# Routing weights by DMA instead of by selection matmuls, in one core's four-layer kernel

## The chip, the core and the metric

The kernel runs on one core of one Trainium2 chip. The core has a matrix engine (PE) with a queue of its own for loading weights (PEld), a vector engine (DVE), a scalar engine (ACT) and a general engine (POOL); SP, a fifth sequencer, issues the transfers here. SBUF and PSUM are the two on-chip memories, both of 128 partitions; PSUM comes in banks of 128 x 512 words of 32 bits. The metric is the time of one launch in device microseconds.

## The reference, cut to what matters

The input is a sequence of 2,048 tokens of width 128. Four layers follow; each adds an attention-like part and a feed-forward part (FFN) to it, both on a normalised copy. The change touches three FFNs, each of them routed: a small matmul gives every token a score per expert, the best few experts get a weight, and the experts' outputs are summed with these weights.

```python
# layer 0: 16 experts of width 64, the best 4; layer 1 alike with the best 2 and a shared expert
g = jnp.einsum('th,ehi->tei', x, w1)
u = jnp.einsum('th,ehi->tei', x, w3)
act = jax.nn.silu(g) * u
expert_out = jnp.einsum('tei,eih->teh', act, w2)
out = jnp.einsum('teh,te->th', expert_out, scores)
...
# layer 2: 8 experts of width 256, the best 2
h = jax.nn.relu(jnp.einsum('nd,edh->enh', xf, W1) + b1[:, None, :])
y = jnp.einsum('enh,ehd->end', h, W2) + b2[:, None, :]
out = jnp.einsum('end,ne->nd', y, comb)
```

All of it is float32 with most entries of `scores` and `comb` zero. The kernel computes every expert for every token and multiplies the hidden values by the weight before the second matmul.

## The kernel before, in words

The tokens lie in four chunks of 512. Inside the FFNs the hidden units are on the partitions and the tokens of a chunk in the free dimension, 128 hidden units at a time: a block. The first FFN has 8 blocks per chunk (two experts of 64 units each), the second 9 (eight, and the shared expert as block 8, called plain), the third 16 (two blocks per expert). Float32 accuracy comes from splitting each operand into a high part, rounded to 'fp32r', and a low part, the rest: `mm3` (lines 767 to 769) is three matmuls per product. Weights arrive in pieces in a staging buffer STG and POOL splits them (lines 2349, 2350).

Each engine runs its own program; there is no scheduler at work, and semaphores alone order them. One list, `slots()`, names the stages chunk by chunk, and every engine walks it. Between blocks, hooks put in steps of the next chunk's normalisation and routing.

A block of a gated FFN goes through these steps. PE's up matmuls fill a G bank (`gate_banks` in the profile), its gate matmuls a U bank (`up_banks`). ACT applies silu from G to a buffer in SBUF (`B`, line 923). DVE's gate (line 1066) multiplies that with U. One PE matmul spreads the routing weights (line 964): SCT, the transposed weights of the chunk (copied by ACT from the bank `route_bank`, line 556), times a constant selection matrix `sel16` in WE, so that each partition of the bank `spread_bank` gets the weight of its expert. DVE's weigh (line 1082) multiplies by that bank; it runs one block behind gate. ACT rounds the result to the high part (line 1025), POOL subtracts for the low part (line 1109), and PE's down matmuls add it to the sum bank (`y_bank`). In the third FFN there is no gate: ACT's relu (line 927) goes to SBUF, weigh follows, and one spread serves two blocks, with two banks in turn. There the down matmuls run 5 blocks behind the up matmuls. The last two low parts of a stage are DVE's, all others POOL's.

The waits around the change: the up matmul of block n+2 waits until silu (or relu) of block n has emptied its bank; the selection matmul waits until weigh has emptied the bank before; gate waits for silu and for U; weigh waits for the spread bank. SP's program is only loads of x, of the raw weights and of pieces (each when its staging buffer is free), and the stores at the end.

The constants `sel16` are two pieces of the first group, which POOL rounds at the start (line 2345). The stretches of the three FFNs in the trace are 46 to 151, 288 to 390 and 412 to 547 us from the span's start.

## Time and profile before

| | |
|---|---|
| launches without a profile | 811.73 and 819.70 us, median 815.71 |
| the profiled execution | 820.17 us |
| its span, first to last instruction | 818.4 us |
| mean granted PE clock, share of full | 0.931 |
| PE busy | 718.8 us, 88% |
| DVE busy | 621.1 us, 76% |
| ACT busy | 531.5 us, 65% |
| POOL busy | 380.8 us, 47% |
| transfers | 11.67 MB, 14 GB/s on average |

The times of single instructions and stretches come from the profiled execution, counted from the start of its span. A busy share over the whole span mixes stages: it says which engine is busiest on average, not which one sets the end of a stage. Idle time of an engine costs something only where others wait for its work.

### The profile page before, as it was taken

To read this page: it belongs to the slowest core of one execution; us is meant where nothing else is said; L and a number is where in the kernel's file an instruction comes from. 1 tells how busy PE (TensorE), PEld (TensorE's weight loads), DVE (VectorE), ACT (ScalarE), POOL (GpSimd) and SP (SyncE) were. 2 spreads that over 40 slices of the span, in tenths; PEclk is the share of its full clock that TensorE was granted. 3 is DMA by queue.
4 is the path that set the end of the run, shared out by engine and by line. 5 is a ranking of instruction groups with operands and counts; after the bars stand their busy time and mean duration, and the time that the engine had idled before them with its cause. 6 is when DMAs were issued, how large, how long until landed. Compare 5 with 4: busy or idle time off the path is not lost.

```text
span 818.4 us, 12167 instructions
## 1 busy us (share of the span) xinstructions
PE 718.8 (88%) x4018; PEld 469.4 (57%) x4018; DVE 621.1 (76%) x1441; ACT 531.5 (65%) x834; POOL 380.8 (47%) x394
## 2 busy tenths in 40 slices
PE   3989899888888899999778999998799899997877
PEld 2767677555565477777556677763233333333666
DVE  6887876665756657877768779989988868886784
ACT  5355456757564656565626766777788867877675
POOL 5727756421531145554219977764333325521330
PEclk9989999958878599999869999999999989999999
DMA  4200000100100000000001000000000000000001
GB/s 139 84 13 18 14 16 14 42 28 14 40 5 30 1 2 1 1 1 1 0 2 38 1 2 0 1 1 0 1 1 1 1 0 1 1 1 1 2 0 52
DMA packets 9615, 11.67 MB, mean 14 GB/s; under 512 B 721, under 2 KB 5713, under 8 KB 9553
## 3 DMA queue, kind: packets, MB, share of 16 engines
q1 hardware_dynamic: 9552, 10.89, 4.6%
q8 instruction: 33, 0.54, 0.3%
q14 instruction: 30, 0.24, 0.1%
HBM read 9.84 MB, written 1.05 MB: 13 GB/s over the span
## 4 chain that ended last, share of the span: by engine, by line
PE 48%; DVE 20%; POOL 13%; ACT 10%; issue 8%; DMA 0%; DVEq 0%; ACTq 0%; POOLq 0%
POOL rbuf L1109 3%; PE y_bank L767 3%; PE up_banks L1417 3%; PE gate_banks L767 2%; PE gate_banks L769 2%; POOL WL L2350 2%; PE gate_banks L768 2%; PE y_bank L769 2%; PE y_bank L768 2%; PE gate_banks L1404 2%; DVE B L1929 2%; PE up_banks L767 2%; DVE B L1927 2%; PE up_banks L769 2%; PE up_banks L768 2%
## 5 line engine op out<-in xcount | busy, mean ns | idle before, releaser
L1109 POOL TENSOR_TENSOR rbuf<-B,rbuf 128x512 fp32r<-128x512 f32 x96 | 124.2, 1297 | 82.7 <-ACT rbuf L1025 82.0
L1066 DVE TENSOR_TENSOR B<-B,up_banks 128x512 f32<-128x512 f32 x68 | 46.5, 684 | 40.8 <-PE up_banks L769 22.9
L923 ACT ACTIVATE B<-gate_banks 128x512 f32<-128x512 f32 x68 | 40.6, 598 | 53.6 <-PE gate_banks L769 52.5
L1082 DVE TENSOR_TENSOR B<-B,spread_bank 128x512 f32<-128x512 f32 x96 | 64.7, 680 | 10.6 <-ACT B L927 4.8
L1025 ACT ACTIVATE rbuf<-B 128x512 fp32r<-128x512 f32 x100 | 62.5, 625 | 14.2 <-DVE B L1082 11.2
L767 PE MATMUL gate_banks<-XH,WH 128*128 128x512 f32 x152 | 67.0, 441 | 0.0
L769 PE MATMUL gate_banks<-XH,WL 128*128 128x512 f32 x152 | 62.5, 411 | 0.0
L768 PE MATMUL gate_banks<-XL,WH 128*128 128x512 f32 x152 | 62.4, 410 | 0.0
L508 POOL TENSOR_SCALAR small<-small 128x4 f32<-128x4 f32 x32 | 8.1, 252 | 114.4 <-DVE small L398 114.0
L927 ACT ACTIVATE B<-gate_banks,WR 128x512 f32<-128x512 f32 x64 | 43.9, 687 | 20.4 <-PE gate_banks L769 19.8
L1939 ACT ACTIVATE B<-B,VEC 128x1024 f32<-128x1024 f32 x48 | 54.9, 1143 | 0.0
L767 PE MATMUL y_bank<-rbuf,WH 128*128 128x512 f32 x102 | 43.6, 427 | 9.2 <-POOL rbuf L1109 5.6
L1943 ACT ACTIVATE B<-B 128x1024 f32<-128x1024 f32 x28 | 29.6, 1059 | 24.0 <-DVE B L1935 23.9
L2350 POOL TENSOR_TENSOR WL<-STG,WH 128x512 fp32r<-128x512 f32 (+3 forms) x34 | 40.9, 1204 | 2.8
L1606 DVE TENSOR_REDUCE small<-gate_banks 128x8 f32<-128x512 f32 x32 | 22.0, 686 | 26.4 <-PE gate_banks L1404 26.3
L1109 POOL TENSOR_TENSOR WL<-B,WH 128x512 fp32r<-128x512 f32 x30 | 40.0, 1342 | 3.8 <-ACT WH L1025 3.6
L964 PE MATMUL spread_bank<-SCT,WE 128*128 128x512 f32 x80 | 34.6, 432 | 7.4 <-DVE B L1082 6.3
L1828 POOL TENSOR_SCALAR WH<-WK 128x512 fp32r<-128x512 f32 x22 | 13.8, 626 | 58.4 <-issue 29.9
L769 PE MATMUL y_bank<-rbuf,WL 128*128 128x512 f32 x102 | 40.6, 398 | 0.0
L768 PE MATMUL y_bank<-rbuf,WH 128*128 128x512 f32 x102 | 40.4, 396 | 0.0
L1417 PE MATMUL up_banks<-WR,B 128*128 128x128 f32 x128 | 27.0, 348 | 14.2 <-ACT B L1526 14.2
L509 POOL TENSOR_TENSOR small<-small,VEC 128x4 f32<-128x4 f32 x36 | 37.3, 1035 | 3.0
(381 smaller groups left out, 2184.6 us busy)
## 6 DMA issues: line engine op xcount, KB each, us to landing
STG<-in_w_split SPq DMA_DIRECT2D x27, 256.0 KB, 2.7
X<-in_x SPq DMA_DIRECT2D x4, 256.0 KB, 4.5
out<-X SPq DMA_DIRECT2D x4, 256.0 KB, 2.3
WR<-in_w_raw SPq DMA_DIRECT2D x1, 524.5 KB, 3.9
STG<-in_w_exact SPq DMA_DIRECT2D x2, 256.0 KB, 2.8
STG<-in_w_split SPq DMA_DIRECT2D x5, 64.0 KB, 1.9
STG<-in_w_split SPq DMA_DIRECT2D x1, 192.0 KB, 2.3
STG<-in_w_split SPq DMA_DIRECT2D x1, 128.0 KB, 2.1
```

What stands on the lines that cost most here:

```text
L767: nc.tensor.matmul(dst, w[0], x[0], start=start, stop=False)
L768: nc.tensor.matmul(dst, w[0], x[1], start=False, stop=False)
L769: return nc.tensor.matmul(dst, w[1], x[0], start=False, stop=stop)
L923: nc.scalar.activation(act_out(f, n), G[n % 2][:, :], ACT.Silu).then_inc(act_done, 1)
L927: nc.scalar.activation(act_out(f, n), G[n % 2][:, :], ACT.Relu, bias=raw("b1_2", b, 1))\
L1025: nc.scalar.activation(parts(f, n)[0], hidden(f, n), ACT.Copy).then_inc(hh_ready, 1)
L1066: nc.vector.tensor_tensor(MO[n % 2], AO[n % 2], U[n % 2][:, :], ALU.mult).then_inc(mul_done, 1)
L1082: nc.vector.tensor_tensor(hidden(f, n), src, spread_bank(f, c, b), ALU.mult).then_inc(h_ready, 1)
L1109: e_.tensor_tensor(lo, hidden(f, n), hi.bitcast(F32), ALU.subtract).then_inc(hl_ready, 1)
L1417: i = nc.tensor.transpose(U[u][:, q * P:(q + 1) * P], PRB[u][:, q * P:(q + 1) * P], ident)
L1939: nc.scalar.activation(CS[p % 4], AB[p % 4], ACT.Sin, scale=-TURN, bias=half_pi).then_inc(cos_ready, 1)
L2350: nc.gpsimd.tensor_tensor(WL[:, at_:at_ + n], s_, hi.bitcast(F32), ALU.subtract)\
```

## The change

The selection matmuls, their matrix and their bank are gone. ACT copies the 16 rows of the transposed weights that hold the third copy of the routing weights to SBUF (SCX) at the point where it copied the whole bank, and still copies the bank to SCT. For every spread SP issues two transfers: each reads one row of SCX 64 times and writes 64 partitions of one of three buffers (SPB: the two that silu wrote before, and a new one, SPX). DVE writes that third copy of the weights (line 499 of the changed kernel; four small instructions per chunk in the third FFN, one in the others).

DVE's gate now multiplies U with the spread weights and no longer waits for silu; ACT's silu and relu write back to their own PSUM bank; weigh multiplies that bank with gate's result (in the third FFN with the spread weights) directly behind gate. So a G bank is free only when weigh is done: the up matmul of block n+2 waits for the weigh of block n. The third FFN gets four such banks in place of two, the two spread banks being free.

In the third FFN every fourth block's low part (15 of 64) moves from POOL to DVE, three blocks behind weigh, and each low part there waits until all earlier ones are done, on either engine. In SP's program the loads of weight pieces now stand between the spreads: a piece is issued when the walk is four blocks past the place where its staging buffer came free, or two blocks before its use. Two waits at stage ends follow the new buffers, and the last stage's buffers in WE move elsewhere.

```diff
-        WE = sb("WE", [P, NEXACT], F32R)
+        SCX = sb("SCX", [P, CH])
+        SPX = sb("SPX", [P, CH])
...
+                whole = SC2[:, :, 2 * NH:3 * NH].rearrange("p t (e d) -> p t e d", d=D_)
+                for k in parts:
+                    i = nc.vector.tensor_copy(whole[:, k, :, 0] if D_ == 1 else whole[:, k.start, :, :], src_(k))
...
             if pos == 10:
                 a.wait_ge(weights_t, r + 1)
+                for g_ in range(max(8 * r - 3, 0), 8 * r):
+                    a.wait_ge(spread_loaded[g_ % 3], 32 * (g_ // 3 + 1))
+                rows = slice(2 * NH, 3 * NH)
+                nc.scalar.activation(SCX[rows, :], R[rows, :], ACT.Copy).then_inc(weights_row, 1)
                 nc.scalar.activation(SCT[:, bass.ds(c % 2 * CH, CH)], R[:, :], ACT.Copy)\
                     .then_inc(weights_sb, 1)
...
-        SP2, Y2 = [SP[:, :], U[1]], [Y[:, :], U[0]]
+        G4, Y2 = [G[0], G[1], SP[:, :], U[1]], [Y[:, :], U[0]]
+        SPB = [buf[0], buf[1], SPX[:, :]]
...
+        def first_bank(f, n):
+
+            return G4[n % 4] if deep_of(f) else G[n % 2]
...
+        def spread_no(f, c, b):
+
+            return f.spread0 + f.spread * c + b // f.spread_every
+
+        def spread_wait(eng, f, c, b):
+            g_ = spread_no(f, c, b)
+            eng.wait_ge(spread_loaded[g_ % 3], 32 * (g_ // 3 + 1))
+            return SPB[g_ % 3]
...
         def ffn_first(pe, f, c, b):
             n = block_no(f, c, b)
-            if in_stage(f, c, b, 2):
-                pe.wait_ge(act_done, n - 1)
-            mm3(G[n % 2][:, :], wh(f.up, b * P), (chunk(XH, c, PAD), chunk(XL, c, PAD)), True, True)\
+            if deep_of(f):
+                if in_stage(f, c, b, 4):
+                    pe.wait_ge(h_ready, n - 3)
+                elif b >= 2:
+                    body_start(pe, f.tail, 0)
+            elif in_stage(f, c, b, 2):
+                pe.wait_ge(h_ready, n - 1)
+            mm3(first_bank(f, n)[:, :], wh(f.up, b * P), (chunk(XH, c, PAD), chunk(XL, c, PAD)), True, True)\
                 .then_inc(first_full, 1)
...
-            if f.gate:
-                if in_stage(f, c, b, 2):
-                    a.wait_ge(mul_done, n - 1)
-                nc.scalar.activation(act_out(f, n), G[n % 2][:, :], ACT.Silu).then_inc(act_done, 1)
+            bank_ = first_bank(f, n)[:, :]
+            if b == f.plain_block:
+                a.wait_ge(h_ready, n - 1)
+                nc.scalar.activation(MO[n % 2], bank_, ACT.Silu).then_inc(act_done, 1)
+            elif f.gate:
+                nc.scalar.activation(bank_, bank_, ACT.Silu).then_inc(act_done, 1)
             else:
-                if in_stage(f, c, b, 4):
-                    a.wait_ge(h_ready, n - 3)
-                nc.scalar.activation(act_out(f, n), G[n % 2][:, :], ACT.Relu, bias=raw("b1_2", b, 1))\
-                    .then_inc(act_done, 1)
+                nc.scalar.activation(bank_, bank_, ACT.Relu, bias=raw("b1_2", b, 1)).then_inc(act_done, 1)
...
-                if b == 0:
-                    pe.wait_ge(weights_sb, f.router0 + c + 1)
-                if deep_of(f) and in_stage(f, c, b, 4):
-                    pe.wait_ge(h_ready, n - 2)
-                elif deep_of(f):
-                    body_start(pe, f.tail, 0)
-                elif in_stage(f, c, b, 1):
-                    pe.wait_ge(h_ready, n)
-                o = EXACT_AT["sel16"][0] + b // f.spread_every * P
-                nc.tensor.matmul(spread_bank(f, c, b), WE[:, o:o + P], SCT[:, bass.ds(c % 2 * CH, CH)],
-                                 start=True, stop=True).then_inc(spread_full, 1)
...
-                v.wait_ge(act_done, n + 1)
                 v.wait_ge(second_full, n + 1)
                 if in_stage(f, c, b, 2):
                     v.wait_ge(h_ready, n - 1)
-                nc.vector.tensor_tensor(MO[n % 2], AO[n % 2], U[n % 2][:, :], ALU.mult).then_inc(mul_done, 1)
+                if b == f.plain_block:
+                    v.wait_ge(act_done, n + 1)
+                    other = MO[n % 2]
+                else:
+                    other = spread_wait(v, f, c, b)
+                nc.vector.tensor_tensor(MO[n % 2], other, U[n % 2][:, :], ALU.mult).then_inc(mul_done, 1)
             def weigh(c, b):
                 n = block_no(f, c, b)
-                v.wait_ge(mul_done if f.gate else act_done, n + 1)
+                v.wait_ge(act_done, n + 1)
+                if f.gate:
+                    v.wait_ge(mul_done, n + 1)
                 if deep_of(f):
                     if in_stage(f, c, b, 4):
                         v.wait_ge(hl_ready, n - 3)
                 elif in_stage(f, c, b, 3):
                     v.wait_ge(hl_ready, n - 2)
-                src = MO[n % 2] if f.gate else act_out(f, n)
                 if b == f.plain_block:
-                    nc.vector.tensor_copy(hidden(f, n), src).then_inc(h_ready, 1)
+                    nc.vector.tensor_copy(hidden(f, n), MO[n % 2]).then_inc(h_ready, 1)
                 else:
-                    v.wait_ge(spread_full, f.spread0 + f.spread * c + b // f.spread_every + 1)
-                    nc.vector.tensor_tensor(hidden(f, n), src, spread_bank(f, c, b), ALU.mult).then_inc(h_ready, 1)
+                    other = MO[n % 2] if f.gate else spread_wait(v, f, c, b)
+                    nc.vector.tensor_tensor(hidden(f, n), other, first_bank(f, n)[:, :], ALU.mult).then_inc(h_ready, 1)
             for b in range(f.blocks):
                 if f is FFN0 and (c, b) == (0, 1):
                     centre_weights(v, chain)
                 if f.gate:
-                    late = lagged(f, c, b, 1)
-                    if len(late) > 1:
-                        weigh(*late.pop(0))
                     gate(c, b)
-                    for at_ in late:
-                        weigh(*at_)
-                else:
-                    weigh(c, b)
+                weigh(c, b)
+                for at_ in lagged(f, c, b, 3):
+                    if not low_on_pool(f, *at_) and block_no(f, *at_) < f.block0 + NC * f.blocks - 2:
+                        low(nc.vector, v, f, block_no(f, *at_))
...
-            if e_ is nc.vector and n:
+            if n and (e_ is nc.vector or f is FFN2):
...
-            return c * f.blocks + b < NC * f.blocks - 2
+            k = c * f.blocks + b
+            return k < NC * f.blocks - 2 and not (f is FFN2 and k % 4 == 3)
...
+            def piece(i):
+                _, _, _, _, col, n = PIECES[i]
+                if i >= STAGES:
+                    sp.wait_ge(piece_ready, i - STAGES + 1)
+                sp.dma_start(STG[:, i % STAGES, 0:n], w_split[:, col:col + n]).then_inc(piece_loaded[i % STAGES], 16)
+                loads[0] += 1
+
+            def due(i, slot, b):
+
+                if i < STAGES:
+                    return True
+                freed, used = piece_at[i - STAGES], piece_at[i]
+                return (freed[0], freed[1] + 4) <= (slot, b) or used <= (slot, b + 2)
+
+            def spread(f, c, b):
+                g_ = spread_no(f, c, b)
+                if b == 0:
+                    sp.wait_ge(weights_row, f.router0 + c + 1)
+                if (c, b) == (0, 0) and f is FFN0:
+                    sp.wait_ge(made_high, 1)
+                    sp.wait_ge(made_ready, 1)
+                if (c, b) == (0, 0) and f is FFN1:
+                    sp.wait_ge(p_turned, NU)
+                if g_ >= 3:
+                    f2 = FFNS[(g_ - 3) // (8 * NC)]
+                    c2, s2 = divmod((g_ - 3) % (8 * NC), 8)
+                    n2 = block_no(f2, c2, s2 * f2.spread_every + f2.spread_every - 1)
+                    sp.wait_ge(h_ready if deep_of(f2) else mul_done, n2 + 1)
+                for h_ in range(2):
+                    r_ = 2 * NH + 2 * (b // f.spread_every) + h_
+                    sp.dma_start(SPB[g_ % 3][64 * h_:64 * h_ + 64, :], bcast(SCX[r_:r_ + 1, :].unsqueeze(1), [1, 64, CH]))\
+                        .then_inc(spread_loaded[g_ % 3], 16)
+
+            for slot, (body, c, _, _, _) in enumerate(slots()):
+                if not isinstance(body, Ffn):
+                    continue
+                for b in range(0, 8 * body.spread_every, body.spread_every):
+                    while loads[0] < len(PIECES) and due(loads[0], slot, b):
+                        piece(loads[0])
+                    spread(body, c, b)
```

PE's program at the first FFN, two blocks around the routing of a later chunk; `gate_banks` is G, `up_banks` U, `route_bank` the transposed weights. Before:

```order
L767 MATMUL up_banks<-XH,WH 128x512
L768 MATMUL up_banks<-XL,WH 128x512
L769 MATMUL up_banks<-XH,WL 128x512
L964 MATMUL spread_bank<-SCT,WE 128x512
L767 MATMUL y_bank<-rbuf,WH 128x512
L768 MATMUL y_bank<-rbuf,WH 128x512
L769 MATMUL y_bank<-rbuf,WL 128x512
L762 MATMUL route_bank<-WR,SC 128x128 x4
```

and changed:

```order
L778 MATMUL up_banks<-XH,WH 128x512
L779 MATMUL up_banks<-XL,WH 128x512
L780 MATMUL up_banks<-XH,WL 128x512
L778 MATMUL y_bank<-rbuf,WH 128x512
L779 MATMUL y_bank<-rbuf,WH 128x512
L780 MATMUL y_bank<-rbuf,WL 128x512
L773 MATMUL route_bank<-WR,SC 128x128 x4
```

The selection matmul between gate and down matmuls is gone: nine matmuls a block in place of ten; nothing else moves on PE.

DVE's program at the start of the first FFN: the rows with `up_banks` are gate, `BN_STATS` and the line 417 (421) are the next chunk's normalisation, the rows with WR centre weights of a later stage. Before:

```order
L1066 TENSOR_TENSOR B<-B,up_banks 128x512
L395 BN_STATS small<-X 128x6 x4
L398 BN_AGGR small<-small 128x2 x4
L661 TENSOR_REDUCE small<-WR 128x32
L662 TENSOR_SCALAR small<-small 128x32
L663 TENSOR_TENSOR B<-WR,small 128x256
L666 CAST WH<-B 128x256
L667 TENSOR_TENSOR WL<-B,WH 128x256
L1066 TENSOR_TENSOR B<-B,up_banks 128x512
L1082 TENSOR_TENSOR B<-B,spread_bank 128x512
L417 TENSOR_SCALAR XN<-X,small 128x128 x4
```

and changed:

```order
L1072 TENSOR_TENSOR B<-B,up_banks 128x512
L1089 TENSOR_TENSOR B<-B,gate_banks 128x512
L399 BN_STATS small<-X 128x6 x4
L402 BN_AGGR small<-small 128x2 x4
L672 TENSOR_REDUCE small<-WR 128x32
L673 TENSOR_SCALAR small<-small 128x32
L674 TENSOR_TENSOR B<-WR,small 128x256
L677 CAST WH<-B 128x256
L678 TENSOR_TENSOR WL<-B,WH 128x256
L1072 TENSOR_TENSOR B<-B,up_banks 128x512
L1089 TENSOR_TENSOR B<-B,gate_banks 128x512
L421 TENSOR_SCALAR XN<-X,small 128x128 x4
```

Weigh of the first block moves ahead of the statistics and the centring, directly behind its gate.

DVE's program in the third FFN, in a later chunk, changed; a weigh reads a slot of the spread weights (`SPX` or a `B`) and one of the four banks (`gate_banks`, `spread_bank`, `up_banks`):

```order
L1089 TENSOR_TENSOR B<-SPX,gate_banks 128x512 x2
L1089 TENSOR_TENSOR B<-B,spread_bank 128x512
L1113 TENSOR_TENSOR WL<-B,WH 128x512
L809 TENSOR_TENSOR X<-X,norm_bank 128x512
L1089 TENSOR_TENSOR B<-B,up_banks 128x512
```

The low part at line 1113 is new on DVE, with a weigh of three blocks later ahead of it; on POOL the rows that read `WH` come one at a time in place of two.

## Rows read from the trace of the kernel before

**Rows 1.** Windows of the three FFNs: stretch, length, busy PE, PEld, DVE, ACT, POOL, PEclk, DMA

```profile
46.00:151.00 105.00, 95.50 (x441) 74.89 (x441) 80.66 (x201) 60.93 (x101) 67.13 (x71) 0.95 0.06 15
288.00:390.00 102.00, 97.67 (x442) 76.38 (x440) 75.73 (x206) 58.35 (x97) 51.01 (x46) 0.98 0.00 1
412.00:547.00 135.00, 122.17 (x528) 94.41 (x527) 112.95 (x276) 89.55 (x152) 101.55 (x92) 0.95 0.02 7
```

**Rows 2.** Timeline of PE, first FFN: start, duration, instruction

```profile
141.36 0.39 PE L964 MATMUL spread_bank<-SCT,WE 128*128 128x512 f32 x1
141.59 0.39 PE L767 MATMUL y_bank<-rbuf,WH 128*128 128x512 f32 x1
```

**Rows 3.** Instructions of line 964: count, then least, median and greatest ns

```profile
L964 PE MATMUL spread_bank<-SCT,WE x80: 390/402/793, 51.2 to 536.9; 128*128 128x512 f32 x80
L964 PE MATMUL up_banks<-SCT,WE x16: 393/402/628, 425.3 to 540.4; 128*128 128x512 f32 x16
```

**Rows 4.** Chain of waits, 424 to 470 us: shares by line

```profile
by line: POOL rbuf L1109 27.6%; POOL WL L1109 26.4%; POOL WL L2350 18.6%; issue 15.1%; POOL WH L2349 8.7%; POOL WMN L703 1.4%; POOL small L509 0.7%; POOL VBF L702 0.7%; POOL VBF L701 0.6%; POOL small L508 0.5%; POOLq L2342 0.1%
```

**Rows 5.** Groups on POOL, third FFN: count, busy us, mean ns, idle before

```profile
L1109 POOL TENSOR_TENSOR rbuf<-B,rbuf 128x512 fp32r<-128x512 f32 x32 | 41.6, 1306 | 11.3 <-ACT rbuf L1025 11.1
...
L1109 POOL TENSOR_TENSOR WL<-B,WH 128x512 fp32r<-128x512 f32 x30 | 40.0, 1342 | 3.8 <-ACT WH L1025 3.6
```

**Rows 6.** Waits of PE in the three FFNs: total us, times, longest

```profile
PE spread_bank L964 <- DVE B L1082: 2.8, 4, 0.9
...
PE spread_bank L964 <- DVE B L1082: 0.9, 2, 0.6
...
PE spread_bank L964 <- DVE B L1082: 2.6, 3, 1.4
...
PE up_banks L964 <- DVE B L1082: 1.6, 3, 0.8
```

**Rows 7.** Chain of waits, 0 to 56 us: start, length, step

```profile
33.05 0.59 POOL WE L2345
```

**Rows 8.** DMA issues of the page: count, size, median us to landing

```profile
STG<-in_w_split SPq DMA_DIRECT2D x27, 256.0 KB, 2.7
```

**Rows 9.** Timeline of DVE and ACT, start of the first FFN

```profile
46.89 0.69 DVE L1066 TENSOR_TENSOR B<-B,up_banks 128x512 f32<-128x512 f32 x1 [0.50 <-ACT B L923]
47.17 0.60 ACT L556 ACTIVATE SCT<-route_bank 128x512 fp32r<-128x512 f32 x1
...
52.73 1.11 DVE L417 TENSOR_SCALAR XN<-X,small 128x128 f32<-128x128 f32 x4
```

**Rows 10.** Timeline of ACT and DVE, start of the third FFN

```profile
417.14 0.60 ACT L556 ACTIVATE SCT<-route_bank 128x512 fp32r<-128x512 f32 x1 [3.88 <-PE route_bank L762]
...
418.72 0.69 DVE L1082 TENSOR_TENSOR B<-B,spread_bank 128x512 f32<-128x512 f32 x1 [1.76 <-PE spread_bank L964]
```

**Rows 11.** Timeline of ACT and DVE, start of the second FFN

```profile
287.92 0.59 ACT L556 ACTIVATE SCT<-route_bank 128x512 fp32r<-128x512 f32 x1
...
293.32 0.69 DVE L1082 TENSOR_TENSOR B<-B,spread_bank 128x512 f32<-128x512 f32 x1 [0.15 <-PE spread_bank L964]
```

**Rows 12.** Groups on DVE, third FFN, columns as in rows 5

```profile
L417 DVE TENSOR_SCALAR XN<-X,small 128x128 f32<-128x128 f32 x12 | 10.2, 910 | 0.6 <-POOL small L509 0.6
L427 DVE TENSOR_SCALAR XN<-Z,small 128x128 f32<-128x128 f32 x8 | 9.2, 1204 | 0.0
...
L435 DVE TENSOR_TENSOR XL<-X,XH 128x512 fp32r<-128x512 f32 x5 | 6.5, 1301 | 0.2
...
L489 DVE CAST SC<-small 128x16 fp32r<-128x16 f32 x16 | 4.9, 371 | 0.1
...
L1109 DVE TENSOR_TENSOR WL<-B,WH 128x512 fp32r<-128x512 f32 x2 | 1.4, 692 | 1.4 <-POOL rbuf L1109 1.3
```

**Rows 13.** Groups on DVE, whole span: line 435

```profile
L435 DVE TENSOR_TENSOR XL<-X,XH 128x512 fp32r<-128x512 f32 x32 | 28.2, 880 | 2.3 <-ACT X L539 0.8 <-ACT X L533 0.5
```

**Rows 14.** DMA over 0 to 60 us in 40 slices: GB/s of each slice

```profile
GB/s 0 212 355 323 312 381 42 0 0 0 0 35 139 173 10 172 20 154 4 171 0 131 31 318 55 0 0 0 0 0 0 0 0 0 0 0 0 5 11 164
```

More of the change, by code:

```diff
@@ L99, in pieces @@
         for name in names:
-            kind = "exact" if name in EXACT_AT else "split"
-            at, n = (EXACT_AT if kind == "exact" else SPLIT_AT)[name]
+            if name in EXACT_AT:
+                continue
+            kind = "split"
+            at, n = SPLIT_AT[name]
             for k in range(0, n, PIECE):
@@ L282, in build @@
         mul_done = sem("mul_done")
-        spread_full = sem("spread_full")
+        spread_loaded = [sem(f"spread_loaded{k}") for k in range(3)]
         act_done = sem("act_done")
@@ L992, in ffn_pe @@
                     hook(LATE_ROUTE)
-                for at_ in lagged(f, c, b, 1 if f.gate else 0):
-                    spread(*at_)
                 for at_ in lagged(f, c, b, f.lag):
@@ L1134, in ffn_pool @@
                 elif b % 3 == 2:
-                    work()
+                    work(b)
         def stage0_pe(pe, c, hook):
@@ L1394, in attn_scores @@
             else:
-                pe.wait_ge(act_done, NC * FFN0.blocks)
+                pe.wait_ge(h_ready, NC * FFN0.blocks)
             if N > LAG:
@@ L2307, in build @@
         block = ctx.enter_context(nc.Block())
[L2309 to L2325 removed]
+        piece_at, now = {}, [(0, 0)]
         @block.gpsimd
@@ L2330, in _, with work @@
             state = [0]
-            def work(limit):
+            def work(limit, at=None):
                 i = state[0]
@@ L2358, in _ @@
                 work(0)
-            for body, c, tail, norm, route in slots():
+            for slot, (body, c, tail, norm, route) in enumerate(slots()):
+                now[0] = (slot, 99)
                 def hook(pos):
@@ L2366, in _ @@
                 elif isinstance(body, Ffn):
-                    ffn_pool(g, chain, body, c, hook, lambda: work(limit))
+                    ffn_pool(g, chain, body, c, hook, lambda b: work(limit, (slot, b)))
                 elif body in ("keys", "queries"):
@@ L2444, in _ @@
             tail_pe(pe, 8, NC - 1)
+        @block.sync
+        def _(sp):
+            for c in range(NC):
+                sp.dma_start(tiles(X, c), x_in[bass.ts(c, CH), :].rearrange("(t p) d -> p t d", p=P))\
+                    .then_inc(x_loaded[c], 16)
+                if c == 0:
+                    sp.dma_start(WR[:, :], w_raw).then_inc(raw_loaded, 16)
+            loads = [0]
+            def piece(i):
[29 more added lines that the diff above has]
+                if not isinstance(body, Ffn):
+                    continue
+                for b in range(0, 8 * body.spread_every, body.spread_every):
+                    while loads[0] < len(PIECES) and due(loads[0], slot, b):
+                        piece(loads[0])
+                    spread(body, c, b)
+            while loads[0] < len(PIECES):
+                piece(loads[0])
+            for c in range(NC):
+                sp.wait_ge(res_done, count(8, c) + 1)
+                sp.dma_start(out[bass.ts(c, CH), :].rearrange("(t p) d -> p t d", p=P), tiles(X, c))\
+                    .then_inc(out_stored, 16)
+            sp.wait_ge(out_stored, 16 * NC)
```

51 lines of the change are left out of this document (12 added, 39 removed).

## The prediction

> **What bounds the kernel now.** I read the busy times by stage first [rows 1]. The change touches three stretches, the routed FFNs: 105, 102 and 135 us of a span of 818.4 us. In the first two the PE is busy in 91% and 96% of the stretch and every other engine in at most 77%, so work taken off the PE counts there. In the third, PE, DVE and POOL are at 90%, 84% and 75%, too near each other to name one bound from shares.
>
> Then the spacing of the matmuls, because a matmul's own duration overlaps the next: two neighbours start 0.23 us apart at the full clock [rows 2]. That spacing, not the 0.40 us of the row, is what a matmul costs a dense PE. The selection matmuls are 80 + 16 = 96 [rows 3], 32 in each FFN.
>
> Then the chain of waits in the third FFN's first 46 us, 424 to 470 [rows 4]: nearly all of it is POOL, with low parts at 54% and the splitting of weight pieces at 27%. There, and only there, POOL leads. The low parts are 62 instructions of 1.31 and 1.34 us [rows 5].
>
> **The change, part by part.**
>
> *Selection matmuls go.* 32 x 0.233 = 7.5 us of PE in each FFN. In the first two FFNs the PE is the dense engine, so I count 7.5 us in each. In the third the PE's share is real only where POOL doesn't lead; I count it inside that stage's sum below. The PE also waited before these matmuls, 2.8, 0.9 and 2.6 + 1.6 = 4.2 us in the three FFNs, each time for DVE's weigh to release the one bank [rows 6]. I count no gain for these 7.9 us: the up matmul of block n+2 now waits for the weigh of block n, since the activation stays in its bank, so the same late DVE holds the same PE one instruction further. Bounds: 0 to 7.9 us.
>
> *Two pieces fewer to split at the start.* The chain of the start runs through POOL's rounding of a selection piece, 0.59 us [rows 7], so 0.6. The other one lies behind the chain. Gain 0.6 us.
>
> *Weights now come by DMA.* ACT copies 16 rows to SBUF (the existing copy of the whole bank takes 0.60 us; I take the same), SP issues two DMAs, they land, and DVE's gate or weigh goes on. No row shows a DMA from SBUF to SBUF, nor one that reads a row 64 times. Nearest is the 256 KB load: same bytes, same queue, same 2 KB rows, 2.7 us to landing [rows 8]. I take 2.7 us for a pair, the value of that nearest row; the low end is a landing at once, the high end the last rival below. In steady state it is issued when the gate three blocks earlier is done, over 6 us ahead of its use at 9 x 0.233 = 2.1 us a block, so it is hidden; SP's other work there is the weight pieces. A piece behind a spread waits for that spread's gate, at most about a block, and the new order issues pieces blocks ahead of their use: 0.
>
> It is not hidden at the start of a stage. In the first FFN the first gate ran at 46.89, before the routing weights were there at 47.17, since only weigh needed them [rows 9]. Now the gate is the consumer: 47.17 + 0.60 + 2.7 = 50.5, so it starts 3.6 us later. Queued behind it on DVE are weigh, the statistics, the centring of weights, and the normalisation at 52.73, which the PE's next transposes wait for. So I charge 3.6 us in full (0.9 if the DMA took nothing). In the third FFN the weigh at 418.72 becomes 417.14 + 0.60 + 2.7 = 420.4, which is 1.7 us later [rows 10]. In the second FFN the copy at 287.92 lets the first gate go at 291.2; its weigh behind it ends at 291.2 + 2 x 0.69 = 292.6, before the old one began at 293.32 [rows 11], so nothing. At the later chunks of the first FFN the same 3.3 us stand against two blocks of up and down matmuls, 4.2 us; with gate and weigh behind it (2 x 0.68) at most 0.5 us shows, three times. I count 0, bound 1.5.
>
> *The order on DVE and ACT.* Gate no longer waits for the activation, and weigh follows gate at once. Two DVE operations per block stay, each with one PSUM operand, so 0. The activation writes PSUM in place of SBUF on an engine that idles a third of these stretches or more [rows 1]: 0.
>
> *Fifteen low parts move from POOL to DVE, with 12 small copies of the weights in that stretch (three chunks of four).* POOL gives up 15 x 1.32 = 19.8 us of 101.6. The next bound is DVE, so I make its budget. A low part reads two SBUF operands; on DVE it took 0.69 us with POOL idle [rows 12], and the like subtraction at L435 takes 0.88 us over the program and 1.30 us in this stretch, where POOL is busy [rows 12, 13]. I take 0.88, since POOL will be freer: +13.2 us, bounds 10.4 and 19.5. The copies are like the cast at L489, 0.37 us [rows 12]: +4.4 us. Against that DVE now loses time to POOL: its four normalising steps took 1.11 us together beside an idle POOL [rows 9] but 0.91 us each here, and L427 1.20 us each [rows 12]. Against 0.28 us alone, and 0.69 for L435, that is (10.2 - 3.3) + (9.2 - 2.2) + (6.5 - 3.5) = 17 us of loss. With a fifth of POOL's work gone I give back a fifth, 3.4 us. Sum: 113.0 + 13.2 + 4.4 - 3.4 = 127 us busy of 135. DVE idles 22 us now; I leave it 5 (1.8 of it is there before the first weigh [rows 10], 1.7 is the later DMA, 1.5 is a guess for the rest). The third FFN then takes 132 us: a gain of 3 us. So POOL's 19.8 us and PE's 7.5 us are mostly not paid out: DVE is late next.
>
> **Sum**, against the profiled execution's own 820.17 us (span 818.4): -0.6 (start) - 7.5 + 3.6 (first FFN) - 7.5 (second) - 3 (third) = -15.0, so **805 us**. That is 1.3% under the median of the runs shown, 815.7. About 2% is what a measurement here can tell from no change: 799.4 to 832.0.
>
> **Rivals.**
>
> *All of the relief is paid out.* The bank waits of the first two FFNs don't come back (2.8 + 0.9 = 3.7), the first FFN's later start is caught up by a PE with slack behind it, and with low parts at 0.69 us on DVE the third FFN gains what its chains lose: of the 19 low parts or so that POOL's first 46 us hold (54% of 46 us by 1.3) five go, 6.6 us, and behind them the PE gains its part of 7.5 us by time, 77 / 135, 4.3. For it: the up matmuls of the third FFN get four banks. Against: DVE at 84% before it gets more. -0.6 - 7.5 - 7.5 - 3.7 - 10.9 = -30.2: 790 us.
>
> *DVE becomes the bound of the third FFN.* Low parts at 1.30 us (+6.3) and the exposed chunk starts (+1.5): 813 us. The new rule that low parts run in order across DVE and POOL speaks for it, since DVE then waits whenever POOL is late, and weigh waits behind. If these waits reach 1.5 us each, 15 of them make 22 us more and the kernel slower, 835; I give that tail a twentieth.
>
> *The row that is read 64 times is the limit (slower).* Each pair of DMAs reads two neighbouring rows of SBUF 64 times. If these reads can't be shared among the DMA engines, a pair takes longer than a block. It decides from 105 / 32 = 3.3 us a pair in the first FFN, 3.2 in the second, 4.2 in the third. The 16 engines together reached 381 GB/s at the start [rows 14], 24 each; if a row were served at one engine's rate, 262 KB would take 11 us, and 96 of them 1056 us in place of 342: some 1530 us. At 4.2 us a pair it would be 820 + 29 + 32 = 880. For it: no row shows such a source. Against: no row shows a limit by source either; the loads spread over all engines. The Trainium skill ("SBUF — State Buffer", section "Door 1: The DMA port swizzle") has a rule that speaks for this rival: DMA bandwidth depends on how many of the 16 SBUF ports the partitions reach, four neighbouring partitions share one, and partitions 0 to 3 alone measured 27.6 GB/s. By that figure, as an estimate, a pair takes 9.5 us and the kernel about 1390. No run here shows it.
>
> **Chances.** Forecast (796 to 811) 0.37; all paid out (784 to 796) 0.26; DVE bound (811 to 832) 0.12; waits across DVE and POOL over 832, 0.05; rows limited 0.20, of which 0.07 under 880. The forecast's part below 799.4 is about 0.07, so faster 0.33, within 2% 0.42, slower 0.25. The range 787 to 880 leaves out about 0.06 below and 0.13 above. The likeliest cases' own range is 787 to 832.
>
> **What would show it.** In the changed profile the second FFN should be some 7 us shorter with the PE as dense as before; if it isn't, the PE was not its bound. The first gate should start some 3 us after the copy of the 16 rows. A spread DMA should land in 2 to 3 us; 4 or more means the last rival. In the third FFN, POOL's low parts should be 47, DVE busy near 127 us and DVE's low parts near 0.9 us each; means near 0.7 with the stretch under 129 us would be the first rival. The prediction also fails if the thinner PE loses its clock, granted at 0.95 to 0.98 in these stretches [rows 1].

## The result

The changed kernel takes 1364.6 us (median of 11 runs, 1353.4 to 1370.3) against 819.9 us (10 runs): a ratio of 1.666, 95% interval 1.659 to 1.673. The forecast, 805 us in 787 to 880, was wrong; what came is the third rival. The page of the changed kernel has busy times, the DMA share in 40 slices of the span, and the DMA issues:

```profile
PE 843.5 (62%) x3922; PEld 539.8 (40%) x3922; DVE 618.7 (45%) x1480; ACT 539.2 (40%) x846; POOL 357.2 (26%) x377
...
DMA  3588888888000078888888258887888500000001
...
B<-SCX SPq DMA_DIRECT2D x128, 128.0 KB, 15.4
SPX<-SCX SPq DMA_DIRECT2D x64, 128.0 KB, 15.5
STG<-in_w_split SPq DMA_DIRECT2D x27, 256.0 KB, 3.3
```

A spread transfer lands 15.4 us after its issue, where a load of twice the bytes took 2.7 [rows 8]. The DMA view over 100 to 300 us of the changed kernel says why: the DMA engines are busy nearly all the time (tenths of each slice), and together move 26 to 28 GB/s in most slices; at the start of the kernel before they moved 381 [rows 14].

```profile
DMA  8998688998979878985898998789889984899898
GB/s 55 28 27 51 49 26 27 28 41 27 31 45 27 27 41 27 27 27 67 28 31 27 39 28 27 32 43 27 29 81 27 28 27 28 27 30 27 38 28 27
```

From here on a stage is measured from its first to its last high part on ACT, which cuts off both ends alike in every kernel. The windows of the three FFNs (columns as in [rows 1], granted clock and DMA share near the end), first before, then changed:

```profile
53.80:147.70 93.90, 87.10 (x406) 68.08 (x409) 71.36 (x178) 55.62 (x92) 62.71 (x66) 0.98 0.06 16
295.00:387.00 92.00, 88.67 (x399) 69.11 (x399) 69.55 (x184) 53.02 (x89) 47.53 (x40) 0.99 0.00 1
426.10:543.90 117.80, 110.14 (x487) 85.72 (x486) 102.19 (x229) 84.49 (x145) 99.43 (x90) 0.99 0.03 8
```

```profile
63.60:341.30 277.70, 132.46 (x371) 94.97 (x370) 68.31 (x187) 57.45 (x94) 64.97 (x71) 0.64 0.86 36
499.20:766.10 266.90, 129.36 (x367) 90.66 (x367) 69.75 (x189) 54.33 (x91) 47.72 (x41) 0.67 0.83 30
816.80:1083.90 267.10, 139.00 (x454) 101.97 (x453) 101.34 (x256) 86.89 (x147) 79.49 (x75) 0.71 0.84 33
```

The spans differ by 1364.8 - 818.4 = 546.4 us; 183.8 + 174.9 + 149.3 = 508 of them lie in these three windows, and 32 just ahead of them, where DVE waits 12.7 to 13.8 us for the first pair of each FFN. No engine is near its bound in the windows; DVE in the first FFN waits 205 us for transfers (waits: total, times, longest):

```profile
DVE B L1072 <- DMA B<-SCX: 140.9, 21, 11.0
DVE B L1072 <- DMA SPX<-SCX: 64.5, 10, 11.0
```

Eight pairs a chunk in 73 us are 9.1 us a pair in the first FFN, 8.7 in the others: 262,144 bytes at 29 to 30 GB/s. The PE, waiting, loses its clock as well: 0.64 to 0.71 of full on average, a mix of its two levels of 1.2 and 2.4 GHz.

For five of the variants below (e8, f4, g2, g3 and h1) the profiled execution was among the slower ones; the granted clock was 0.94 to 1.00 in the stretches that are quoted from them.

### The profile page after: what moved, and what is told of

It reads as the page before. It is cut to its first block, busy times and chain, and to the rows that moved or that the text cites. A ratio compares the mean times of both kernels' runs of the same rounds, so it can differ in the third digit from the quotient of the medians.

```text
span 1364.8 us, 12164 instructions
## 1 busy us (share of the span) xinstructions
PE 843.5 (62%) x3922; PEld 539.8 (40%) x3922; DVE 618.7 (45%) x1480; ACT 539.2 (40%) x846; POOL 357.2 (26%) x377
## 4 chain that ended last, share of the span: by engine, by line
DMA 26%; PE 11%; DVE 7%; ACT 3%; issue 3%; SPq 2%; POOL 1%; DVEq 0%; ACTq 0%; POOLq 0%
DMA B<-SCX 15%; DMA SPX<-SCX 10%; SPq L2474 2%; PE route_bank L1887 1%; PE gate_banks L1869 1%; DVE B L1935 1%; DVE B L1933 1%; DVE B L1089 1%; PE route_bank L1890 1%; DVE XN L421 1%; PE up_banks L1867 1%; PE gate_banks L1860 1%; ACT B L1949 1%; PE up_banks L1869 1%; PE spread_bank L1890 1%
## 5 line engine op out<-in xcount | busy, mean ns | idle before, releaser
L945 ACT ACTIVATE gate_banks<-gate_banks 128x512 f32<-128x512 f32 x64 | 37.2, 583 | 263.8 <-PE gate_banks L780 263.7
L778 PEld LDWEIGHTS gate_banks<-XH,WH 128*128 128x128 f32 x120 | 31.6, 263 | 220.9 <-DVE B L1089 211.7
L1089 DVE TENSOR_TENSOR B<-B,gate_banks 128x512 f32<-128x512 f32 x86 | 58.7, 686 | 67.0 <-DMA B<-SCX 61.1
L1072 DVE TENSOR_TENSOR B<-SPX,up_banks 128x512 f32<-128x512 f32 x21 | 14.4, 688 | 141.9 <-DMA SPX<-SCX 141.9
L778 PE MATMUL y_bank<-rbuf,WH 128*128 128x512 f32 x102 | 56.2, 551 | 15.8 <-POOL rbuf L1113 13.4
L778 PE MATMUL up_banks<-XH,WH 128*128 128x512 f32 x104 | 54.6, 525 | 6.0 <-DVE XL L439 4.8
L1945 ACT ACTIVATE B<-B,VEC 128x1024 f32<-128x1024 f32 x48 | 54.9, 1143 | 0.0
L779 PE MATMUL up_banks<-XL,WH 128*128 128x512 f32 x104 | 53.3, 512 | 0.0
L780 PE MATMUL up_banks<-XH,WL 128*128 128x512 f32 x104 | 53.0, 509 | 0.0
L779 PE MATMUL y_bank<-rbuf,WH 128*128 128x512 f32 x102 | 51.4, 504 | 0.0
L1027 ACT ACTIVATE WH<-B 128x512 fp32r<-128x512 f32 x32 | 20.1, 628 | 71.3 <-DVE B L1089 69.5
L566 ACT ACTIVATE SCX<-route_bank 16x512 f32<-16x512 f32 x12 | 7.1, 589 | 103.6 <-DMA B<-SCX 65.5
L745 PE MATMUL norm_bank<-WR,XN 128*128 128x128 f32 x92 | 20.3, 361 | 39.2 <-DVE X L809 27.7
## 6 DMA issues: line engine op xcount, KB each, us to landing
B<-SCX SPq DMA_DIRECT2D x128, 128.0 KB, 15.4
```

The lines of the kernel that those rows point to most:

```text
L778: nc.tensor.matmul(dst, w[0], x[0], start=start, stop=False)
L779: nc.tensor.matmul(dst, w[0], x[1], start=False, stop=False)
L780: return nc.tensor.matmul(dst, w[1], x[0], start=False, stop=stop)
L945: nc.scalar.activation(bank_, bank_, ACT.Silu).then_inc(act_done, 1)
L1027: nc.scalar.activation(parts(f, n)[0], hidden(f, n), ACT.Copy).then_inc(hh_ready, 1)
L1072: nc.vector.tensor_tensor(MO[n % 2], other, U[n % 2][:, :], ALU.mult).then_inc(mul_done, 1)
```

## The experiments

Stage times come from one profiled execution each, ratios from the timed runs. Edits are shown shortened.

### What of the source is the limit

Four kernels change what the spread transfers read; e1 to e3, and f3 below, also copy all 128 rows to SCX.

```
-SCX[r_:r_+1] read 64 times, r_ = 32 + 2 * g + h_
+SCX[64*h_ : 64*h_+64]                      # e1: 64 different rows
+SCX[r_:r_+4], each 16 times, r_ = 4 * g    # e2: four neighbours
+SCX[r_:r_+16:4], each 16 times, r_ = g % 4 # e3: four rows, four apart
+w_split[r_:r_+1, 0:512] read 64 times      # e4: a row of HBM
```

> Each spread transfer reads 64 different rows of SCX, rows 0 to 63 or 64 to 127, in place of one row 64 times; bytes, destinations, queue and waits stay as in the change, and ACT copies all 128 rows to SCX (the weights are wrong, the work is the same). Theory 'port': in the change all 64 reads of both transfers of a pair meet at one place of SBUF that gives some 27 to 29 GB/s, and neighbouring rows share that place. Then 64 rows land in 2 to 3 us and the kernel takes what was forecast without the limit, 790 to 811 us. Theory 'row': the single row is what serialises. Same result here. Theory 'path': transfers from SBUF to SBUF are slow whatever they read. Then a pair stays at 9 us and the kernel near 1365 us.

> Each spread transfer reads four neighbouring rows of SCX (4g to 4g+3 for spread g), each 16 times, and both transfers of a pair read the same four (the weights are wrong, the work is the same). 'port': four neighbours share one place, so nothing is gained: 9 us a pair, near 1365 us in all. 'row': four rows in place of two halve the time of a pair, 4.5 us, so 820 + 40 + 42 + 10 = some 910 us.

> As the experiment with four neighbouring rows, but the four rows lie four apart (r, r+4, r+8, r+12); the shape of the transfers is the same. 'port': four places in place of one, a pair in 9 / 4 = 2.3 us, about a block of the gated FFNs: 795 to 840 us. 'row': as with four neighbours, some 910 us. 'path': 1365 us.

> Each spread transfer reads one row of 512 words of the weights in HBM 64 times in place of a row of SCX (the values are wrong, the work is the same). 'port' and 'row', both being limits of SBUF's read side: a pair lands in 2 to 3 us and the kernel takes 790 to 811 us. If any row that is read 64 times is the limit, wherever it lies, the kernel stays near 1365 us.

Measured: e1 838.5 us (ratio 1.025, 1.017 to 1.033), e2 1201.7 (one run), e3 869.0 (two runs; 1.062, 1.052 to 1.073), e4 846.6 (1.035, 1.028 to 1.042). None of the four met its forecast: e1, e3 and e4 came out 27 to 36 us over the range of 'port', e2 between the two theories. The page of e1, then of e4, on the same transfers:

```profile
B<-SCX SPq DMA_DIRECT2D x128, 128.0 KB, 2.3
```

```profile
B<-in_w_split SPq DMA_DIRECT2D x128, 128.0 KB, 2.9
```

So the way from SBUF to SBUF costs nothing special, and a row of HBM may be read 64 times. The limit is on the read side of SBUF. In transfers of the same shape, four rows four apart take about half the time of four neighbours (chunks of the second FFN of 25.4 to 27.8 us against 54.3 to 54.9), so neighbours do share something. But e2 lies between the theories, at 6.8 to 7.3 us a pair. The DMA view over 40 us of the second FFN, first e2 (440 to 480 us), then e3 (326 to 366), has more of it:

```profile
DMA  2222222222222212222222222232222111100002
GB/s 25 25 25 39 55 29 25 33 23 57 47 43 66 66 31 59 59 47 61 66 59 51 59 78 59 55 70 88 53 49 55 47 29 27 27 23 10 0 10 25
```

```profile
DMA  2222222223222000001222222222222222222220
GB/s 86 90 100 98 100 98 98 100 100 115 100 100 82 33 0 0 0 0 72 98 102 98 102 100 98 100 98 100 100 98 98 100 100 98 100 100 98 98 98 35
```

e2 begins at 25 GB/s and goes on mostly at 43 to 70; e3 stays near 100, four times 25. The later rate of e2 would fit two groups of neighbours read at once, since its next spread reads the next four rows; that is argued, not shown. And both differ from the change in one more thing: their DMA share is 2 tenths, about four of the 16 engines, where the change has 8 to 9. So e3's 100 GB/s may be what four engines reach (24 each in [rows 14]), and only e2 against e3 is a clean comparison. One more kernel keeps one row per transfer and moves the second row four further:

```
-r_ = 2 * NH + 2 * g + h_
+r_ = 2 * NH + 2 * g + 4 * h_
```

> The change, with the second transfer of each pair reading the row four further on, not the neighbour: one row 64 times each, as in the change, on all DMA engines (half of the weights are wrong, the work is the same). 'port': two places, so 9.1 / 2 = 4.6 us a pair and 36 us a chunk in all three FFNs, 838 + 4 x (9 + 12 + 5) = some 940 us. 'row': a row's reads are served one after the other whichever row the other transfer reads: 9 us a pair, near 1365 us.

It took 1111.5 us (one run), 6.2 us a pair, and its transfers landed sooner than the change's 15.4 us:

```profile
B<-SCX SPq DMA_DIRECT2D x128, 128.0 KB, 10.2
```

Rows of a pair that lie apart do help, which 'row' excludes; a factor of 1.45 and not of 2 is less than 'port' said. That the two transfers stand in one queue, one behind the other, would lessen it; this was not tried apart. Shown is that the place shared by neighbouring rows limits, not shown is its exact rule.

### What is left when the source is no limit

e1 and e4 are still slower than before, and by their windows the first FFN carries it, the others little of it (e1: 91.4 and 119.4 us, e4: 94.1 and 120.1, against 92.0 and 117.8). The first FFN of e1, then of e4:

```profile
54.70:168.00 113.30, 89.49 (x375) 68.74 (x378) 77.93 (x187) 56.83 (x94) 62.60 (x67) 0.89 0.34 78
```

```profile
55.40:166.50 111.10, 86.72 (x375) 66.89 (x378) 77.09 (x187) 56.98 (x94) 62.49 (x67) 0.90 0.26 80
```

At the start of its second chunk e1 shows this on ACT, SP and DVE (start, length, instruction, idle time before and its releaser):

```profile
76.22 0.60 ACT L566 ACTIVATE SCX<-route_bank 128x512 f32<-128x512 f32 x1 [2.54 <-PE route_bank L773]
```

```profile
76.85 1.10 SPq L2473 DMA_DIRECT2D SPX<-SCX  x2
77.99 3.40 SPq L2473 DMA_DIRECT2D B<-SCX  x4
```

```profile
81.72 0.69 DVE L1072 TENSOR_TENSOR B<-SPX,up_banks 128x512 f32<-128x512 f32 x1 [4.88 <-DMA SPX<-SCX]
```

The gate waits 4.9 us, and runs 5.5 us after the copy began. Behind it stand weigh, the high part and the low part, and the PE then waits for low parts in this FFN 13.7 us in place of 1.8. The next variant takes the dependence away:

```
             # in SP's spread(), on the variant that reads HBM
-if b == 0: sp.wait_ge(weights_row, f.router0 + c + 1)
```

> As the experiment that reads a row of HBM 64 times (846.6 us), and SP no longer waits for ACT's copy of the 16 rows at the start of a chunk, so the spreads of the next chunk's first blocks are loaded ahead (the values are wrong, the work is the same; nothing is written that a transfer reads). Theory 'chunk start': what is left of the loss when the source is no limit, 17 us in the first FFN, is the first gate of a chunk waiting for copy, issue and landing, and what queues behind it. Then the first FFN falls from 111 us between its first and last high part to 94 to 98, and the kernel to 828 to 834 us. Theory 'bank': the G bank that is held until weigh slows the loop of every block. Then the first FFN stays near 111 us and the kernel near 845 us.

828.9 us (ratio 1.012, 1.007 to 1.017), as expected, and the first FFN is back at its old length:

```profile
54.50:148.50 94.00, 82.12 (x375) 63.44 (x378) 73.89 (x177) 56.97 (x95) 62.22 (x66) 0.96 0.31 92
296.60:388.70 92.10, 81.71 (x367) 62.37 (x367) 73.20 (x186) 53.97 (x91) 47.33 (x40) 0.99 0.29 87
426.90:545.80 118.90, 103.98 (x453) 76.92 (x451) 105.90 (x256) 85.63 (x148) 79.64 (x74) 1.00 0.24 72
```

'Chunk start' is shown: 17 us. Part of them is the clock: the same 375 matmuls keep the PE busy 86.7 us in e4 at a granted clock of 0.90, and 82.1 us here at 0.96. But with every transfer in time the stages are as long as with the selection matmuls, 94.0, 92.1 and 118.9 against 93.9, 92.0 and 117.8, though PE is busy 5 to 7 us less in each. The span is 8.5 us longer all the same. Of these, 6.6 lie behind the third FFN, where the same matmuls keep the PE busy 248.4 us at a clock of 0.96, before the change 242.0 at 0.98. e4, whose program there is that of e5, loses nothing there (273.9 us from its last high part to the end, before 274.5); the cause is open, and ratios near 1.01 say little of the FFNs.

### Complete versions

```
+# e6: each weight in 8 columns of SC2, four apart; 8 rows of SCX read 8 times each
+w_ = SC2[:, :, at_:at_+64].rearrange("p t (a k b) -> p t a k b", a=2, k=8)
+bcast(SCX[r_:r_ + 29:4, :].unsqueeze(1), [8, 8, CH])
+# e7: routing steps of the first FFN at blocks 5: (9,), 6: (10,)
+# g4: e7, a third bank for up matmuls in the first two FFNs, the low parts on POOL
```

> The whole computation, and the source made wide: DVE writes each weight of a chunk into 8 columns, four apart, so that after the transposes SCX holds each row 8 times, four rows apart, and each spread transfer reads 8 rows 8 times each. 'port': 8 places of some 28 GB/s for the two transfers of a pair, 1.2 us and the way; not a limit any more. The kernel then takes what 64 different rows took, 838 us, give or take 8 for the wider copies on DVE. 'row': 8 times the rate of the change's row, the same here. If eight far rows are still a limit, the gates show waits for the transfer in the middle of a chunk and the kernel stays over 850 us.

> As the kernel with 8 copies, and in the first FFN the last two steps of the next chunk's routing one block earlier (blocks 5 and 6 of 8 in place of 6 and 7). 'chunk start': the copy and the first transfers get a block more, 2.1 to 2.8 us at each of three chunk starts, with what queues behind: the kernel is 6 to 12 us faster than with 8 copies alone. 'bank': no change within 3 us, or slower where the PE's transposes then wait for DVE's weights.

> The whole computation, with what the experiments point to put together: 8 copies of each row, four rows apart, the last steps of the routing a block earlier in the first FFN, the third bank for the first two FFNs, and all low parts of the third FFN but the last two on POOL. If the third bank is worth something: 830 to 842 us; if not, 844 to 850 us. By either theory it doesn't beat the kernel before (816 to 820), since the chunk starts still wait for their transfers.

850.8 us (1.041, 1.035 to 1.046), 848.5 (1.037, 1.030 to 1.043) and 841.4 (1.023, 1.014 to 1.031). Eight rows lift the limit, though e6 came out over the 838 us expected: the second FFN, 96.4 us, is 5 us over e1's. DVE's waits for transfers there are 2.2 us longer than e1's, and the PE is busy 2.6 us more, at a clock of 0.97 in place of 0.99; which of them costs the 5 us was not taken apart. The earlier step shortens the first FFN from 110.8 to 103.6 us, but the kernel by only 2 us, within the intervals, where 6 to 12 were expected. g4's FFNs are e7's within 1.6 us, and 7 of the 12 us between their profiled executions lie behind the third FFN, so g4's lower time does not speak for the third bank. No complete version beats the kernel before.

### The second part alone

```
+return k < NC * f.blocks - 2 and not (f is FFN2 and k % 4 == 3)   # e8: on the kernel before
-                             and not (f is FFN2 and k % 4 == 3)   # f4: off the variant e5
```

> The kernel before, with the second part of the change alone: 15 of the third FFN's low parts on DVE, three blocks behind weigh, low parts in order across the two engines. By the terms of the forecast the third FFN gains 1 to 5 us (POOL's chain of the first 46 us is relieved, DVE is late next): 811 to 815 us where the kernel before takes 816. If DVE's waits for POOL, or for the order, dominate, 15 x 1.5 us make it 22 us slower, 838 us.

> The variant with the spreads loaded ahead from HBM, with the 15 low parts back on POOL. By the terms of the forecast the move is worth about 3 us in the third FFN, where POOL leads in the first 46 us: without it the third FFN takes 119 to 123 us in place of 118.9 and the kernel 829 to 833. If DVE's order with POOL costs what the move saves (the low move alone on the kernel before gave a ratio of 1.002), it stays at 117 to 119 us and the kernel at 826 to 829 us.

e8 has a ratio of 1.002 (0.998 to 1.006), and its third FFN takes 120.0 us against 117.8: the gain of 1 to 5 us did not come. f4 takes 825.0 us (1.006, 1.001 to 1.012) and its third FFN 119.0 us, against 118.9 with the move. The move is worth nothing either way. The groups of the third FFN in e5 show that DVE did not fill up as forecast:

```profile
L1113 DVE TENSOR_TENSOR WL<-B,WH 128x512 fp32r<-128x512 f32 x15 | 11.8, 784 | 0.0
...
L431 DVE TENSOR_SCALAR XN<-Z,small 128x128 f32<-128x128 f32 x8 | 5.1, 700 | 0.0
...
L439 DVE TENSOR_TENSOR XL<-X,XH 128x512 fp32r<-128x512 f32 x4 | 3.8, 938 | 0.1
```

```profile
L1113 POOL TENSOR_TENSOR rbuf<-B,rbuf 128x512 fp32r<-128x512 f32 x31 | 40.3, 1301 | 34.3 <-DVE WL L1113 29.7 <-ACT rbuf L1027 3.0
```

DVE is busy only 3.7 us more than before, since its other steps became shorter than in [rows 12] (1.20 to 0.70 us, 1.30 to 0.94). Less work on POOL is one reason, not the only one: in f4, with POOL busy 100.6 us again, the first of these steps takes 0.70 us too, the second 1.17. And POOL now stands idle 29.7 us, waiting for DVE's low parts to keep the order. That is not shown to be the bound either: f4 has no such order to keep, and its stage is as long.

### Where the PE's 7.5 us go

Three edits were each put on e5 and, where they fit, on the kernel before as a partner: no table loads on ACT (f), three quarters of some steps of DVE left out (g), a third bank (g3). A last pair (h) adds to f the transposes of the second FFN's routing one block later.

```
-ACT.Exp, ACT.Sigmoid      +ACT.Silu                       # f1, f2
-for j in range(TL):       +for j in range(1 if n in (1, 3) and c else TL):   # g1, g2
-G[n % 2], h_ready, n - 1  +(G[0], G[1], SP)[k % 3], h_ready, n - 2           # g3
-7: (3, 10)                +7: (3,), 8: (10,)              # h1, h2
```

> The kernel before, with ACT's routing step of the first two FFNs as silu in place of exp and sigmoid, so that ACT no longer loads another table and back at each chunk (two loads of 1.28 us, seven times; the weights are wrong, the work else the same). It is the partner of the next experiment. Theory 'late low part': before, the PE's ten matmuls a block cover nearly all of ACT's delay, so only the PE's waits for low parts in these FFNs go (3.0 and 3.5 us): 810 to 816 us. Theory 'bank', by which the loads don't matter: no change, 816 to 818 us.

> The same edit on the variant with the spreads loaded ahead from HBM (828.9 us; there the first two FFNs take 94.0 and 92.1 us, as before the change, although 32 matmuls are gone in each). Theory 'late low part': the PE that is done sooner waits at each chunk for the low part that ACT's table loads delay (9.6 and 7.8 us in these FFNs); without the loads it doesn't, and each FFN becomes 5 to 8 us shorter: 813 to 818 us, with the first FFN at 87 to 90 us and 3 to 5 us below its partner's. Theory 'bank': the up matmul's wait for weigh sets the pace; the two FFNs stay at 92 to 94 us and the kernel at 826 to 829 us.

> The kernel before with less of the next chunk's work on DVE in the first two FFNs: of the four instructions each that normalise, take the maxima and replace them, one is left (chunks after the first; values wrong, waits as before). It is the partner of the next experiment. Theory 'DVE lumps': before, the PE with ten matmuls a block rides over most of these lumps: the first two FFNs, 93.9 and 92.0 us, become 1 to 5 us shorter each: 808 to 816 us. Theory 'bank' or 'dense PE': unchanged, 816 to 820.

> The same edit on the variant with the spreads loaded ahead from HBM (first two FFNs 94.0 and 92.1 us). 'DVE lumps': what holds the thinner PE is DVE's lump of 3 us and more per chunk, which delays weigh, high and low part and so the down matmuls; without it each FFN becomes 5 to 8 us shorter, 2 to 5 us below its partner's. 'bank': the pace is set by the wait for the held bank in every block; no more than 2 us each, and no shorter than its partner's.

> The variant with the spreads loaded ahead from HBM, and a third bank (the spread bank, which is free) in turn for the up matmuls of the first two FFNs, so that the up matmul of a block waits for the weigh of three blocks before, not two. 'bank': the two FFNs become 4 to 8 us shorter each, 813 to 820 us in all. 'DVE lumps': the PE's waits only move from the bank to the low parts, 92 to 94 us each as without it, 824 to 829 us.

> The variant with the spreads loaded ahead from HBM and without ACT's table loads (second FFN 88.2 us in it), and the last step of the second FFN's routing (the transposes of the weights) one block later, behind block 8 in place of 7. Theory 'two places per chunk': what the thinner PE lost in the second FFN are two waits per chunk, one for the low part that the table loads delay (gone already) and one of 1.6 us for DVE's weights, since weigh now stands ahead of DVE's last routing step. With this one gone too, three times 1.6 us, the second FFN takes 83 to 85 us, and 4 to 6 us less than its partner's: there the 7.5 us of the matmuls show at last. Otherwise, a wait of the same size at the next step takes its place and the second FFN stays at 87 to 89 us.

> The partner: the kernel before without ACT's table loads (second FFN 89.3 us) and with the same step one block later. The PE doesn't wait for these transposes there, so nothing is to be gained: 88 to 91 us in the second FFN by either theory, and 814 to 822 us in all.

| edit | first FFN, on e5 / before | second FFN, on e5 / before | ratio, on e5 / before |
|---|---|---|---|
| none | 94.0 / 93.9 | 92.1 / 92.0 | 1.012 / 1 |
| no table loads (f2 / f1) | 95.7 / 95.8 | 88.2 / 89.3 | 1.001 / 1.002 |
| less on DVE (g2 / g1) | 91.5 / 91.0 | 91.9 / 91.0 | 0.994 / 0.998 |
| third bank (g3) | 94.3 / - | 91.0 / - | 1.004 / - |
| no table loads, late transposes (h1 / h2) | 95.0 / 95.5 | 85.8 / 89.0 | 0.995 / 0.998 |

In the second FFN the pair h shows 3.2 of the 7.5 us, less than the 4 to 6 expected. PE's waits there tell the way. Before, beside 0.9 us for weigh [rows 6]:

```profile
PE y_bank L767 <- POOL rbuf L1109: 1.9, 2, 1.0
```

and in e5, f2 and h1 in turn:

```profile
PE y_bank L778 <- POOL rbuf L1113: 6.5, 8, 1.5
PE route_bank L773 <- DVE SC L499: 3.9, 3, 1.3
```

```profile
PE route_bank L773 <- DVE SC L499: 4.5, 3, 1.5
PE y_bank L778 <- POOL rbuf L1113: 2.7, 5, 1.2
```

```profile
PE y_bank L778 <- POOL rbuf L1113: 4.1, 5, 1.5
PE gate_banks L778 <- DVE B L1089: 1.4, 3, 0.5
```

From the kernel before to e5 the PE's waits grow from 2.8 to 10.4 us, about what its matmuls gave up. Then f2 shortens the wait for low parts, h1 removes the one for the transposes, and each time another grows. The held bank by itself is not the cause (g3), DVE's lumps are not (g2 gains no more than g1). In the first FFN the waits grow alike, from 6.7 to 11.9 us, 8.3 of them for low parts, and none of the edits brought the thinner PE more than half a microsecond ahead of its partner: it waits 5.8 to 9.4 us for low parts in each of them, against 1.8 in the kernel before. Why these come late there stays open.

## Why the prediction was wrong

**The failed step** is "Weights now come by DMA": "I take 2.7 us for a pair, the value of that nearest row". A pair took 9, and its transfers landed after 15.4 us. The nearest row was near in bytes, queue and row length, but not in the one property that counted: its source lay in HBM, where the new source is two neighbouring rows of SBUF. The rival had this, with a chance of 0.20, and its price by the engines' rate, 11 us a pair and some 1530 us, was too high by a fifth of the pair. The sentence of the Trainium skill ("SBUF — State Buffer", section "Door 1: The DMA port swizzle") was the best price at hand: its 27.6 GB/s for partitions 0 to 3 gave 9.5 us a pair and about 1390 us as an estimate; the trace shows 27 GB/s in most slices, 9 us and 1364.6. With its rule that four neighbours share one port the trace agrees in part: four neighbours stayed slow, four rows four apart did not, yet two rows four apart, in two transfers of one queue, gained 1.45 and not 2.

**The other terms**, with the transfers no limit:

- Chunk starts, "I count 0, bound 1.5": 17 us in the first FFN (e4 against e5). The 3.3 us were too small, 3.6 to 5.7 from the start of the copy to the gate in e1; and the sum set them against two blocks of the PE, where e5, in which no gate waits there, has the next chunk's first gate 1.4 us after the start of that copy. It also left out the high and low part that queue behind weigh.
- PE, "I count 7.5 us in each": 0 in the first FFN, 0 in the second. "Every other engine in at most 77%" did not make the PE the bound: its waits were small because ten matmuls covered the others' delays, and nine cover them less (2.8 to 10.4 us in the second FFN).
- Waits for the bank, "I count no gain": in e5's second FFN the PE has no wait for weigh left (its rows above), so that gain did come, and was spent on low parts and transposes.
- Third FFN, "a gain of 3 us": 1.1 us lost (e5). Low parts at 0.78 us against the 0.88 taken; DVE busy 3.7 us more, not 14. Without the low parts DVE is busy 94.1 us in e5 and 100.3 in f4, so POOL's 20 us less gave back 6.2, where the sum had 3.4. "DVE is late next" is not borne out, and what bounds this stage stays open: neither POOL's relief nor the thinner PE shortened it.
- "A spread DMA should land in 2 to 3 us; 4 or more means the last rival": they landed after 15.4, so this test named the cause.

## What to carry to other kernels

Before work is moved to the DMA, ask which rows the transfer reads, not only how many bytes: a broadcast of one SBUF row ran at 27 GB/s, a fourteenth of the 378 that loads reached at the start of the same kernel, and spreading the source over 64 rows, or taking it from HBM, brought it back to 2.3 and 2.9 us. An engine that is busy 96% of a stage, as the PE in the second FFN, need not bound it: the waits that its work covers come out when the work goes. Test the relief by itself, with everything new taken out of the way (here e5), before its price goes into a sum.

## What the runs showed of the hardware

- One SBUF row, or two neighbours, read again and again by 16 DMA engines: 27 GB/s in all, with the engines busy to 86%. Here a busy DMA share told nothing of the bytes moved.
- SP itself was held while transfers were slow: four took 18.4 us to issue in the changed kernel (202.2 to 220.6 us), where four of e1's took 3.4. A weight piece behind them came 13.4 us after its issue in 100 to 300 us.
- A subtraction of 64 elements on DVE took 0.23 us in the first FFN of e1 and on average 1.18 in the second (three of them, 3.5 us), where POOL's low part ran beside each. POOL's busy share is no measure of it: the step at line 431 took 0.70 us on average with POOL busy 67% of the third FFN (e5) and 85% (f4), single ones 0.33 to 1.32.
